# Attention and expert layer on one core: another order of loads, splits and projections in the prologue

### What is the reference?

```python
x = x + tanh(g_xattn[0]) * cross_attention(layernorm(x), ctx, ctx, Wq, Wk, Wv, Wo, bo)
x = x + tanh(g_ffn[0]) * top2_experts(layernorm(x), router_w, w_gate, w_up, w_down)

# cross_attention: x and ctx are 32 x 128 x 128, 16 heads of 64, all in float32
qh = (query @ Wq.T).reshape(b, q, 16, 64) / 8      # Wq, Wk, Wv: 1024 x 128
kh = (key @ Wk.T).reshape(b, k, 16, 64)
vh = (value @ Wv.T).reshape(b, k, 16, 64)
attn = softmax(einsum('bqhd,bkhd->bhqk', qh, kh), axis=-1)
out = einsum('bhqk,bkhd->bqhd', attn, vh).reshape(b, q, 1024) @ Wo.T + bo
```

### Which lines change?

The first inputs (x of unit 0) are loaded ahead of all weights. Wq is loaded in one piece, and Wq, Wk and Wv with eight neighbouring rows (4 KB) to a partition instead of eight rows that lie 128 apart; the columns of a turned block are then every eighth feature, and the two splits write them to their places with a stride of eight elements. Wv is loaded ahead of Wo, and the second inputs ahead of Wo. The four query parts of unit 0 go ahead of its key parts; the first scores come before the value weights are turned. On VectorE the first normalization goes behind the split of Wq, and the second unit's statistics, normalization and turn go behind the value weights' split, the first maxima and the second maxima; the first octet's normalization of probabilities goes ahead of the copy of Wo.

```diff
-PROLOGUE = [("XT", 0, 0)] + [("QK", k, 0) for k in range(8)] + [("XT", 0, 1), ("V", 0, 0), ("V", 1, 0), ("RW", 0, 0),
+PROLOGUE = [("XT", 0, 0)] + [("QK", k, 0) for k in (0, 2, 4, 6, 1, 3, 5, 7)] + [("XT", 0, 1), ("V", 0, 0), ("V", 1, 0), ("RW", 0, 0),
             ("QK", 0, 1), ("QK", 1, 1)]
...
+        def by_block(weights, half):
+            return weights[:, :].rearrange("k (p c) -> k c p", c=NCH)[:, 4 * half:4 * half + 4, :]
+
+        def blocks(bank):
+            return bank[:, :].rearrange("k (c p) -> k c p", c=4)
...
-            by_chunk = Wq.rearrange("(c p) d -> p c d", p=P)
-            sp.dma_start(w_stage[0][:, 0:4, :], by_chunk[:, 0:4, :]).then_inc(wq_half_loaded, 16)
-            load(0, 0)
-            sp.dma_start(w_stage[0][:, 4:8, :], by_chunk[:, 4:8, :]).then_inc(w_loaded[0], 16)
-            sp.dma_start(w_stage[1], Wk.rearrange("(c p) d -> p c d", p=P)).then_inc(w_loaded[1], 16)
+            def load_weights(w, rows):
+                sp.dma_start(w_stage[w], rows.rearrange("(p c) d -> p c d", p=P)).then_inc(w_loaded[w], 16)
+
+            sp.dma_start(x_in[0][:, :, :], x[0:UB].rearrange("b t d -> t b d")).then_inc(x_loaded[0], 16)
+            load_weights(0, Wq)
+            sp.dma_start(c_in[0][:, :, :], ctxt[0:UB].rearrange("b t d -> t b d")).then_inc(c_loaded[0], 16)
+            load_weights(1, Wk)
+            load_weights(2, Wv)
+            load(1, 1)
             sp.dma_start(w_stage[3], Wo.rearrange("p (c d) -> p c d", d=P)).then_inc(w_loaded[3], 16)
-            sp.dma_start(w_stage[2], Wv.rearrange("(c p) d -> p c d", p=P)).then_inc(w_loaded[2], 16)
-            load(1, 1)
...
-                nc.scalar.copy(w_hi[w][:, half * 512:half * 512 + 512], w_ps[w][half][:, :]).then_inc(w_hi_ready, 1)
+                nc.scalar.copy(by_block(w_hi[w], half), blocks(w_ps[w][half])).then_inc(w_hi_ready, 1)
...
(ScalarE)
+            for k in (0, 2, 4, 6):
+                move("QK", k, prologue_fill("QK", k), 0)
             act.wait_ge(small_loaded, 64)
             nc.scalar.activation(tgates[:, :], gates[:, :], ACT.Tanh).then_inc(gates_ready, 1)
-            for k in range(4):
-                move("QK", k, prologue_fill("QK", k), 0)
             for half in range(2):
                 high_weights(2, half)
-            for k in range(4, 8):
-                move("QK", k, prologue_fill("QK", k), 0)
+            exps(0, 0, range(4), early=True)
             move("XT", 0, prologue_fill("XT", 0, 1), 1)
-            exps(0, 0, range(4), early=True)
+            exps(0, 0, range(4, 8), early=True)
             move("V", 0, prologue_fill("V", 0), 0)
-            exps(0, 0, range(4, 8), early=True)
...
(TensorE)
             turn_weights(1)
+            pe.wait_ge(w_moved, 2)
+            for k in (0, 2, 4, 6):
+                fill("QK", k, 0, prologue_fill("QK", k), None)
             pe.wait_ge(w_moved, 4)
-            for k in range(4):
-                fill("QK", k, 0, prologue_fill("QK", k), None)
-            turn_weights(2)
-            for k in range(4, 8):
+            for k in (1, 3):
                 fill("QK", k, 0, prologue_fill("QK", k), None)
             scores(0, 0, [prologue_fill("QK", k) for k in range(4)], early=True)
+            turn_weights(2)
+            for k in (5, 7):
+                fill("QK", k, 0, prologue_fill("QK", k), None)
+            scores(1, 1, [prologue_fill("QK", k) for k in range(4, 8)], early=True)
             fill("XT", 0, 1, prologue_fill("XT", 0, 1), None)
-            scores(1, 1, [prologue_fill("QK", k) for k in range(4, 8)], early=True)
...
(VectorE; the low split takes the same blocks as the high one)
             stats_x(0, 0, 16)
-            norm_x(0, 0)
             for half in range(2):
                 low_weights(0, half)
+            norm_x(0, 0)
             move("XT", 0, None, prologue_fill("XT", 0), 0)
             for half in range(2):
                 low_weights(1, half)
-            stats_x(1, 1, 16)
-            for k in range(4):
-                move("QK", k, None, prologue_fill("QK", k), 0)
-            for half in range(2):
-                low_weights(2, half)
-            norm_x(1, 1)
-            for k in range(4, 8):
+            for k in (1, 3):
                 move("QK", k, None, prologue_fill("QK", k), 0)
             for c in range(2):
                 find_max(0, c, 0)
-            move("XT", 0, None, prologue_fill("XT", 0, 1), 1, None, 1)
+            for half in range(2):
+                low_weights(2, half)
+            stats_x(1, 1, 16)
+            for k in (5, 7):
+                move("QK", k, None, prologue_fill("QK", k), 0)
+            norm_x(1, 1)
             for c in range(2):
                 find_max(1, c, 1)
+            move("XT", 0, None, prologue_fill("XT", 0, 1), 1, None, 1)
             move("V", 1, None, prologue_fill("V", 1), 0)
             ...
             nc.vector.tensor_scalar(bo_t[:, :], bo_b[:, :], tgates[:, 0:1], None, ALU.mult).then_inc(bias_ready, 1)
+            normalize(0, 0)
...
-            normalize(0, 0)
```

More of the change, by code:

```diff
@@ L318, in build @@
         w_loaded = [sem(f"w{c}_loaded") for c in "qkvo"]
-        wq_half_loaded = sem("wq_half_loaded")
         small_loaded = sem("small_loaded")
@@ L880, in turn_weights @@
                 for half in range(2):
-                    pe.wait_ge(wq_half_loaded if w == 0 and half == 0 else w_loaded[w], 16)
+                    pe.wait_ge(w_loaded[w], 16)
                     for c in range(4):
@@ L1197, in low_weights @@
             def low_weights(w, half):
-                at = slice(half * 512, half * 512 + 512)
                 dve.wait_ge(w_hi_ready, 2 * w + half + 1)
-                nc.vector.tensor_tensor(w_lo[w][:, at], w_ps[w][half][:, :], w_hi[w][:, at].bitcast(F32), ALU.subtract)\
+                nc.vector.tensor_tensor(by_block(w_lo[w], half), blocks(w_ps[w][half]),
+                                        by_block(w_hi[w], half).bitcast(F32), ALU.subtract)\
                   .then_inc(w_moved, 1)
```

### What did one profiled run look like?

The page is one execution under the profiler, slowest core; times in us unless marked ns, Lnnn a source line. Parts: engine busy times, 40 slices in busy tenths (PEclk is TensorE's granted clock), DMA queues, the critical chain, the costliest instruction groups (busy, mean ns, idle before and its releaser), DMA issues.

```text
span 621.8 us, 17809 instructions
## 1 busy us (share of the span) xinstructions
PE 575.0 (92%) x5099; PEld 502.6 (81%) x5100; DVE 451.4 (73%) x1398; ACT 434.3 (70%) x1630; POOL 286.8 (46%) x565
## 2 busy tenths in 40 slices
PE   3899999999999999999999999999778998989991
PEld 2788988988888898988889898888766887878770
DVE  3697787887878788777878877787654656756566
ACT  2498788887888788878788887878833565556550
POOL 4185436353352534435253442624425654557752
PEclk9999999999999999999999999999977999999996
DMA  8060000000000000000000110000021322253476
GB/s 228 14 171 18 2 19 19 21 25 18 25 18 17 17 21 27 11 25 17 17 17 25 34 35 9 17 0 19 28 61 39 89 76 70 74 141 99 115 276 186
DMA packets 41195, 33.28 MB, mean 54 GB/s; under 512 B 5305, under 2 KB 37185, under 8 KB 41153
## 3 DMA queue, kind: packets, MB, share of 16 engines
q1 hardware_dynamic: 30864, 17.43, 10.7%
q0 software_dynamic: 4608, 9.51, 4.6%
q10 hardware_dynamic: 5680, 5.84, 2.9%
HBM read 19.03 MB, written 13.73 MB: 53 GB/s over the span
## 4 chain that ended last, share of the span: by engine, by line
PE 86%; DVE 6%; DMA 3%; issue 3%; ACT 1%; POOL 1%; POOLq 0%; DVEq 0%; SPq 0%; ACTq 0%
PE m L997 10%; PE sa L972 10%; PE pj L928 10%; PE pj L889 10%; PE m L984 9%; PE pj L890 7%; PE pj L891 7%; PE pj L1093 5%; PE m L1068 2%; PE sa L889 2%; PE sb L889 1%; PE sa L891 1%; PE sa L890 1%; PE sb L891 1%; PE sb L890 1%
## 5 line engine op out<-in xcount | busy, mean ns | idle before, releaser
L675 POOL DMA_INDIRECT results<-p_buf,places x80 | 77.8, 972 | 51.3 <-DVE p_buf L1416 26.8
L725 ACT ACTIVATE p_buf<-sa,neg_maxa 128x128 f32<-128x128 f32 x256 | 94.3, 393 | 0.0
L735 ACT COPY pT_buf<-m 128x512 f32<-128x512 f32 x128 | 69.2, 600 | 33.0 <-PE m L984 33.0
L725 ACT ACTIVATE p_buf<-sb,neg_maxb 128x128 f32<-128x128 f32 x256 | 91.9, 376 | 0.0
L534 POOL TENSOR_SCALAR ve<-mv 128x1 f32<-128x1 f32 (+1 forms) x48 | 18.6, 388 | 148.7 <-DVE mv L1244 138.7
L619 POOL DMA_INDIRECT sorted_rows<-rows,slot x64 | 66.4, 1037 | 31.5 <-issue 17.8
L972 PE MATMUL sa<-qkT 64*128 64x128 f32 x512 | 73.9, 285 | 0.0
L972 PE MATMUL sb<-qkT 64*128 64x128 f32 x512 | 73.9, 285 | 0.0
L997 PE MATMUL m<-pT_buf,v 128*64 128x128 f32 x1024 | 70.9, 281 | 1.6 <-ACT pT_buf L735 1.6
L928 PE MATMUL pj<-woT,oT 128*128 128x128 f32 x512 | 67.5, 287 | 2.3 <-ACT oT L739 2.3
L972 PEld LDWEIGHTS sa<-qkT 64*128 64x128 f32 x512 | 61.7, 187 | 9.0 <-issue 2.9
(11 more groups left out here) (194 smaller groups left out, 1594.5 us busy)
## 6 DMA issues: line engine op xcount, KB each, us to landing
xt<-sorted_rows SPq DMA_DIRECT2D x80, 65.0 KB, 2.0
qkT<-results ACTq DMA_DIRECT2D x7, 512.0 KB, 5.7
x_in<-in_x SPq DMA_DIRECT2D x16, 128.0 KB, 2.2
c_in<-in_ctx SPq DMA_DIRECT2D x16, 128.0 KB, 2.2
out<-qkT ACTq DMA_DIRECT2D x8, 256.0 KB, 2.6
results<-p_buf,places POOLq DMA_INDIRECT x80, 2.2
sorted_rows<-pad_rows SPq DMA_DIRECT2D x2, 520.0 KB, 5.3
sorted_rows<-pad_rows SPq DMA_DIRECT2D x16, 65.0 KB
```

The source lines that it names most:

```text
L675: nc.gpsimd.indirect_dma_start(results, bass.IndirectOffsetOnAxis(places[:, r:r + 1], axis=0), y[:, r, :], None)\
L725: op = nc.scalar.activation(p_buf[:, c, m % PRING, i * P:(i + 1) * P], s_ps[m % 2][c][:, i * P:(i + 1) * P], ACT.Exp, bias=neg_max[c][:, m ...
L735: nc.scalar.copy(pT_buf[:, c, :], mixed(j, c)[:, :]).then_inc(probsT_ready[c], 1)
```

### What were the times without the change?

| | |
|---|---|
| time, median of 3 runs | 623.65 us (618.59 to 623.75) |
| profiled execution, time and span | 623.59 us, 621.8 us |
| granted TensorE clock, mean | 0.976 |
| busy: TensorE, VectorE, ScalarE, GpSimd | 92%, 73%, 70%, 46% |
| TensorE busy in 0 to 14 us | 3.24 us |
| TensorE busy in 14 to 22 us | 6.60 us |
| TensorE busy in 22 to 30 us | 7.67 us |
| TensorE busy in 30 to 36 us | 6.00 us |
| TensorE busy in 36 to 42 us | 5.18 us |
| TensorE busy in 42 to 50, 50 to 60, 60 to 80 us | 8.00, 10.00, 20.00 us |

### Did it help?

The edit cost 0.97% of the run time.

| | before | changed |
|---|---|---|
| time, median of 6 runs each | 621.8 us (618.59 to 623.75) | 628.15 us (625.7 to 629.89) |
| ratio, 95% interval | | 1.0097 (1.0069 to 1.0125) |
| profiled execution, time and span | 623.59 us, 621.8 us | 625.7 us, 623.9 us |
| first projection starts | 17.18 us | 15.17 us |
| bias product starts | 31.79 us | 35.68 us |

What follows compares the result with a forecast made beforehand. TensorE is busy without a gap from about 42 us, so only bringing that point forward wins: some 3 us and about 1 us, mostly given back, leave about 1.2 us, 623.65 - 1.2 = 622.4 us; predicted 622.2, range 618.0 to 625.2.

Steps and rivals of the forecast that it cites:

- the second unit's late statistics: Prologue, VectorE: statistics behind the value weights' split, near 24 us; GpSimd's root takes 3.8 us, so VectorE idles about 2 us.
- The inputs land near 4 us and the query weight near 7.5: Start of the prologue: inputs loaded in front land near 4 us instead of 6.8, the whole query weight near 7.5.
- TensorE starts its projections near 14.0: Prologue, TensorE: query parts need no key split, so they begin near 14.0 us, some 3 us earlier.
- The normalization runs clear of GpSimd's fills: Prologue, VectorE: the first normalization, clear of GpSimd's fills, ends near 11.3 us and may shrink from 2.3 to 0.6 us.
- The splits keep their length: Prologue, weight splits: the sum gave their strided writes and reads no extra time.
- the strongest way to the other side: Prologue: six strided splits cost double, the late root wait is whole; bias product starts 1.5 us later, kernel takes 625.2 us.
- TensorE's step to full speed comes earlier: Prologue, TensorE: without a pause, its step from 0.21 to 0.12 us a product comes earlier, for about 1 us.
- The bias product starts near 30.6 us: VectorE's product of output bias and its gate, behind the second value part: starts near 30.6 us instead of 31.79.
- some 2 us of idle time: Prologue, VectorE: idle about 2 us for GpSimd's root, with only two moves of 0.7 us between statistics and normalization.
- its 3 us and 1 us gained and the 1.2 us left over: Prologue sum: projections 3 us earlier and TensorE's faster step 1 us, most given back, leaving a gain of about 1.2 us.
- Behind the bias product VectorE works the same list in another order, at the same cost: End of the prologue: VectorE is busy with the same list, reordered, up to the last copy TensorE waits for.
- Nothing behind the prologue changes: From about 42 us on TensorE is busy without a gap, and nothing behind that point changes.

### Why was the prediction wrong?

The prediction was 622.2 us, a gain of over 1 us; measured were 628.15 us against 621.8. **The main cause of the miss is the stride of eight elements in the splits of Wq, Wk and Wv**, which the sum had at nothing. It made each of the six high splits of ScalarE 1.09 to 1.21 us long in place of 0.59, and each of the six low splits of VectorE 1.08 to 1.18 us in place of 0.67 to 0.69. VectorE's bias product, the last point that the prediction put a time to, was forecast at 30.6 us and started at 35.68; with contiguous splits and nothing else changed it started at 32.30, the pipeline's third group of turned probabilities got 3.39 of its 5.40 us back, and the kernel took 625.37 us. With only the strided splits and the row layout that they serve put into the old kernel, that kernel became 4.0 us slower (626.26 against 622.26). The loss itself has a second cause of like size in the medians, the second unit's late statistics, which the sum did count: with strided splits and late statistics both undone the ratio to the kernel before fell from 1.0097 (1.0069 to 1.0125) to 1.0021 (0.9993 to 1.0050).

Point by point:

- *The inputs land near 4 us and the query weight near 7.5; TensorE starts its projections near 14.0, some 3 us earlier.* The landings were 4.73 and 7.54 us. The start was 15.17 us, 2.0 us earlier than before. Of the 1.2 us between, 1.0 is the stride: from TensorE's start on the query weight to the first projection it took 7.50 us, and 6.53 with contiguous splits.
- *The normalization runs clear of GpSimd's fills and shrinks from 2.3 to 0.6 us.* It took 0.63 us, but it was not clear of them: GpSimd's constants ran from 8.4 to 13.4 us, and only the longest of the fills (1.83 us) had ended, at 10.6. In two of the five other executions of the changed order the same normalization took 1.13 and 1.18 us. So the size was in part luck.
- *The splits keep their length.* This is the step that failed. The doubled length stood in the prediction only as the strongest way to the other side, with six operations and 1.5 us. There are twelve, and six stand on the chain one behind the other: of the query weight one high and two low splits before the normalization, which now comes behind them (1.10 and 2.06 us in place of 0.59 and about 1.3), and of the value weight the same before the second unit's statistics (1.15 and 2.11 us in place of 0.60 and 1.29). That is 2.6 us by durations, and the second three fall where TensorE has no other work, which together with the late statistics brought the half clock with it. What the Trainium skill, "SBUF — State Buffer", section "Door 1: The DMA port swizzle", says of 16-byte lines (accesses that go on to a new line each time pay a penalty, so that float32 can be strided by four elements for free) agrees with the trace: a stride of eight float32, 32 bytes, took VectorE 1.08 to 1.18 us where neighbouring columns took 0.67 to 0.69. It is a reason the page offers; the runs show the length, not its mechanism.
- *The second unit's statistics, now behind the value split near 24 us, make VectorE wait about 2 us for GpSimd's root.* They stood at 26.43 us, as the splits ahead of them were longer (23.41 with contiguous splits). VectorE waited 1.71 us. With the statistics back behind the key split that wait was gone and the kernel took 625.09 us in place of 628.15. The mechanism and the size of the wait were right; that it would cost no more than the gain in front was not.
- *TensorE's step to full speed comes earlier.* It did, at 16.4 in place of 21.9 us. What was left out is that it can fall again: TensorE was busy for only 4.23 of the 8 us from 22 to 30. It waited 3.47 us for moves that VectorE does behind the long value split and the statistics, and then for the root, and the granted clock of 30 to 36 us was 0.50, the level of 1.2 GHz, where before it was 1.00. The Trainium skill, "TensorE: Matmul & The Clock Gate", section "What's actually happening", has the same two levels and the fall after idle time. With that idle time filled by spare transposes the clock stayed at 1.00 and the third group came 1.15 us earlier. So the half clock is a cost of over 1 us that follows from the longer splits and the late statistics, not a cause of its own.
- *The bias product starts near 30.6 us.* It started at 35.68. With contiguous splits it started at 32.30, and with the statistics early as well at 30.81. Beyond some 2 us of idle time the prediction gave no terms for what lies between its 3 us and 1 us gained and the 1.2 us left over, so this sum can't be checked further; its 622.4 us and the 622.2 us of its last line differ without a reason.
- *Behind the bias product VectorE works the same list in another order, at the same cost.* This term, too, was put at nothing, and the order was not neutral: from there to the third group it took 19.78 us in place of 18.27. The normalization of probabilities, now ahead of the copy of the router weights, holds the bank for which the next key part waits, and VectorE idles 1.06 and 0.39 us for it. Put back behind the copy, with contiguous splits and early statistics, it took 18.32 us.
- *Nothing behind the prologue changes.* Right as far as one turn can be followed: the delay was 5.40 us at the third group and 5.31 us near 400 us. From there to the end the two profiled executions differed by 3.2 us the other way, with different granted clocks (0.83 before and 0.91 changed, in 430 to 490 us).

With all three undone (contiguous splits, early statistics, the normalization of probabilities back) the kernel took 622.50 us, ratio 1.0008 (0.9989 to 1.0028). What is left of the change, among it the inputs in front, the 4 KB loads and the query parts first, makes no difference larger than some 0.3%. The row layout of the loads, which was kept there without the stride, is therefore hardly a rival to it. What the last of the three is worth by itself, 1.5 us in the traces, the medians don't resolve: 623.44 and 622.50 us, with intervals that overlap.

What stays open is how the 6 us divide in the median. By ratio, undoing the stride (1.0053) and undoing the late statistics (1.0054) gave the same, with intervals of about 0.5% that overlap; by the profiled executions the stride is worth 3.39 us and the statistics 0.63 alone, 1.48 beside contiguous splits. But the first of these was the fastest of its ten executions and the second one of the slowest, and single executions differ in when TensorE reaches full speed and in when it falls back, by 1 to 2 us. That the stride leads is therefore likely and not shown: for it speak the 2.6 us of longer splits on the chain and the run with strided splits in the old order, 4.0 us slower, where some 2.5 of the 3.67 us at the third group are the splits by durations. The late statistics were not tried alone in the old order.

### What carries over to other kernels?

Before a copy or a subtraction gets a strided side so that a load can be contiguous, price it by the number of such operations on the chain: here the load with longer pieces gained nothing that could be measured, and twelve operations got 0.4 to 0.6 us longer each. When an operation is moved behind others on an engine, ask what its result starts elsewhere (here a root of 2.9 us on GpSimd) and which bank the operation behind it holds. And the reordering that let TensorE pause was paid twice here, once for the pause and once, with over 1 us, for the half clock behind it.

### What did the runs show of the hardware?

- Writing 128x512 float32 values from PSUM to SBUF with a stride of 32 bytes took ScalarE 1.07 to 1.21 us in place of 0.59, and VectorE's subtraction, which also reads the strided side, 1.05 to 1.18 in place of 0.67 to 0.69. That is 1.8 to 2.1 times on ScalarE and 1.5 to 1.7 times on VectorE, in four kernels and in both orders of the prologue.
- Loading Wq with 4 KB to a partition instead of pieces of 512 bytes was no clear gain: 512 KB, issued at 1.27 us behind 128 KB of inputs, let TensorE start on it at 7.2 to 8.3 us in six executions; before, the second half could be turned from 8.46, with 256 KB of inputs ahead of it.
- The moment of TensorE's step to full speed varied with nearly the same instructions ahead of it: 16.4, 17.5 and 16.5 us in three executions with strided splits, 14.3, 16.1 and 18.3 us in three with contiguous ones.
